# Embedding gather, pairwise dot products and a small MLP: all ten small tables looked up from the first group on, units turned five blocks ahead, a ring of five

## Chip, cores, metric

One core of a Trainium2 chip (trn2). The metric is device time in microseconds (us) of one execution of the program.

## What is computed

For 2048 samples a row is taken from each of 26 tables of 128 columns (five have 1000 rows, twelve 1250, eight 12500, one 125000), and with the sample's own vector the 27 vectors are multiplied with each other. The 351 products of different vectors and the vector itself go through three layers.

```
e = stack([tbl_f[ids[:, f]] for f in range(26)], axis=1)     # 2048 x 26 x 128
all_emb = concatenate([r_bottom_output[:, None, :], e], axis=1)
gram = einsum('bfd,bgd->bfg', all_emb, all_emb)
z = gram[:, TRIU_I, TRIU_J]                                  # 351 pairs
h = concatenate([z, r_bottom_output], axis=1)
h = maximum(h @ W_top1 + b_top1, 0)                          # 479 x 512
h = maximum(h @ W_top2 + b_top2, 0)                          # 512 x 256
y = h @ W_top3                                               # 256 x 1
```

## The kernel before, in words

The samples stand in 16 tiles of 128, each tile in 4 blocks of 32: 64 blocks, b = 0 to 63. XT holds the vectors of 17 blocks (KEPT), one sample after the other, features along the free axis and the 128 columns on the partitions, as the gram matmuls need them. Its columns come in three ways.

**Gathered tables.** Sixteen tables are fetched by POOL with indirect DMAs (L445) of 128 rows. A *unit* is four of them, 16 tables for the 32 samples of one block. They land in X, a ring of RING = 4 units. A unit is then turned: PE transposes it against the identity into xt_ps and ACT copies it to XT (L459, L694), or, for the units in BY_DMA, ACT splits the words into two planes of 16 bits (L872, split_words), SP starts a transposing DMA (L337, turn) and ACT moves the result to XT (L706). POOL issues unit n when unit n - RING has been turned by PE (xt_full) or split by ACT (planes_ready).

**Looked-up (hot) tables.** The ten smallest tables are held in SBUF in chunks of 128 rows, five tables of 8 chunks and five of 10, each split into two parts that fp32r holds (tab; ACT writes the first part, L916, DVE the second, L798). DVE compares ids with row numbers and gives one-hot columns (L731), with some shared by ACT in groups 0 and 1 (L993, L996), into ONEHOTS = 6 buffers of two chunks. PE multiplies them with the table (L498, two matmuls a chunk), and ACT places the result in XT (place_hot, L883). It is done for a *group* of blocks at once: TAKEN = 8, 9, 9, 10, 9, 10, 9 blocks. The lookups of group n + 1 are cut into slices that run beside the blocks of group n (slice_of). place_hot for a new group waits until XT's slots are free (gram_full). Group 0 is looked up in a head, before block 0.

**Only six tables in group 0.** In group 0 the other four small tables are gathered: tiles 0 and 1 have an extra unit each, (t, None), so there are 66 units. Their pieces are loaded and split in the first six blocks (load_late, LATE_PIECES).

**The gram.** For each sample a matmul of 27 by 26 over XT (L476), 32 a block; the profile records each as two matmuls and two weight loads. DVE turns a tile's grams into Z and folds them (L739, L747, L752), PE transposes those into zt_ps (L512), then come layer 1 (L527, L530; two tiles together, in mlp), layer 2 (L575) and on DVE layer 3.

**PE's order.** After the head, blocks 0 to 15 and block 54 go through step(b), where lookups and the gram stand in turn, in runs of 16 samples, or lookups, half the gram, a piece of the MLP, the other half; blocks 16 to 53 go in pairs, half_tile(b); last_blocks() writes out the rest. ACT's step(b) waits for lookups (place_hot), makes the planes of the units of block b + AHEAD (2), and moves the units of block b + 1. SP's queue holds, in one order, the loads of table pieces, ids, bottom vectors and weights, and the turning DMAs. All semaphore counts are constants.

## Time and profile before

| | |
|---|---|
| Runs | 592.45 us median of 3 (592.26 to 592.88) |
| Profiled execution | 594.2 us, its span from first to last instruction 592.5 us |
| Mean granted TensorE clock | 0.816 |
| PE busy | 414.2 us (70%), 5840 matmuls |
| DVE, ACT busy | 241.7 us (41%), 203.4 us (34%) |
| POOL busy | 261.3 us (44%), 264 gathers |
| DMA | 42.88 MB, 72 GB/s on the mean |

A span is from the first to the last instruction. PE's busy time counts matmuls; weight loads (PEld) run beside them. "issue" in a chain or a wait is time in which the engine waited for nothing that the profile shows. L numbers are lines of the kernel.

### The profile page before, as it was taken

The page shows a single profiled execution, that of the slowest core. Times are in us where ns is not written, and L with a number is a line of the kernel's source. Part 1 is how long each engine was busy: PE and PEld are TensorE (multiplying, and loading weights), DVE is VectorE, ACT ScalarE, POOL GpSimd, SP SyncE. Part 2 cuts the span into 40 slices and gives each one's busy share as a digit, 9 for nine tenths or more (in the row PEclk, how much of TensorE's full clock was granted, in tenths as well). Part 3 has the DMA queues.
Part 4 walks back from the last instruction along what each step waited for, and adds up shares of the span by engine and source line. Part 5 has one row for each costly group of instructions (what it writes and reads, how often), then busy time and mean ns, then how long its engine had stood idle before and what let it go on. Part 6 is the DMA issues. An engine that isn't in the chain of part 4 may idle for free.

```text
span 592.5 us, 13649 instructions
## 1 busy us (share of the span) xinstructions
PE 414.2 (70%) x5840; PEld 355.7 (60%) x5840; DVE 241.7 (41%) x720; ACT 203.4 (34%) x349; POOL 261.3 (44%) x274
## 2 busy tenths in 40 slices
PE   3488777889564946835875767669457885758797
PEld 3386666777454935625764556457446774646686
DVE  5495646654261712432610742225334244230222
ACT  3364442223241514160413442152144252334022
POOL 6645646655643344072315442450453253653420
PEclk9888789899875969675966876698678787868799
DMA  6363442112434234080403431440353233331110
GB/s 201 110 195 91 137 147 68 41 39 49 103 71 84 43 67 85 13 154 23 56 19 72 79 85 28 90 68 14 73 97 66 50 72 65 72 72 38 32 25 2
DMA packets 64203, 42.88 MB, mean 72 GB/s; under 512 B 48784, under 2 KB 56464, under 8 KB 64016
## 3 DMA queue, kind: packets, MB, share of 16 engines
q1 hardware_dynamic: 55024, 24.38, 19.5%
q0 software_dynamic: 8448, 17.32, 12.4%
q8 instruction: 46, 0.75, 0.5%
q10 hardware_dynamic: 672, 0.33, 0.2%
q14 instruction: 13, 0.11, 0.1%
HBM read 31.24 MB, written 0.01 MB: 53 GB/s over the span
## 4 chain that ended last, share of the span: by engine, by line
PE 61%; issue 25%; DVE 5%; another core or an unknown queue 4%; DMA 2%; ACT 2%; SPq 0%; ACTq 0%; DVEq 0%
PE hot_ps L498 20%; PE gram_ps L476 15%; PE h_ps L530 8%; PE xt_ps L498 6%; PE h_ps L575 6%; PE h_ps L527 3%; DVE onehot L731 2%; PE xt_ps L459 2%; PE zt_ps L512 1%; DVE tab L798 1%; DMA turned<-planes 1%; DMA rows_sb<-in_rows_dram 1%; DVE Z L739 1%; DVE h L788 0%
## 5 line engine op out<-in xcount | busy, mean ns | idle before, releaser
L445 POOL DMA_INDIRECT X<-in_table_dram,rows_sb x264 | 259.9, 984 | 306.8 <-ACT planes L872 186.6
L731 DVE TENSOR_SCALAR onehot<-ids_wide,row_value 128x288 fp32r<-128x288 int16 (+2 forms) x575 | 178.7, 379 | 69.6 <-PE hot_ps L498 29.5
L476 PE MATMUL gram_ps<-XT 128*27 128x26 f32 x4096 | 100.1, 203 | 146.7 <-issue 142.2
L476 PEld LDWEIGHTS gram_ps<-XT 128*27 128x27 f32 x4096 | 71.2, 116 | 181.5 <-issue 175.2
L498 PE MATMUL hot_ps<-onehot,tab 128*128 128x288 f32 (+2 forms) x948 | 159.2, 325 | 22.7 <-issue 14.0
L498 PEld LDWEIGHTS hot_ps<-onehot,tab 128*128 128x128 f32 x948 | 146.8, 211 | 26.4 <-issue 24.0
L883 ACT COPY XT<-hot_ps 128x288 f32<-128x288 f32 (+2 forms) x66 | 40.0, 657 | 127.7 <-PE hot_ps L498 81.0
L706 ACT COPY XT<-turned 128x512 int16<-128x512 int16 x82 | 65.1, 876 | 21.5 <-DMA turned<-planes 14.8
L779 DVE COPY stage_sb<-zt_ps 128x384 f32<-128x384 f32 x15 | 8.4, 557 | 123.4 <-PE zt_ps L512 121.2
L908 ACT ACTIVATE stage_sb<-h_ps,b_sb 128x256 f32<-128x256 f32 (+1 forms) x33 | 13.3, 454 | 125.0 <-PE h_ps L530 115.2
L530 PE MATMUL h_ps<-stage_sb,w_sb 128*128 128x256 f32 (+3 forms) x192 | 51.4, 410 | 0.0
L530 PEld LDWEIGHTS h_ps<-stage_sb,w_sb 128*128 128x128 f32 (+1 forms) x192 | 40.6, 220 | 7.0
L872 ACT COPY planes<-X 128x1024 int16<-128x1024 int16 x41 | 44.6, 1089 | 0.0
L575 PE MATMUL h_ps<-w_sb,stage_sb 128*128 128x256 f32 x128 | 41.6, 479 | 2.5 <-DVE h L788 2.1
L739 DVE STREAM_TRANSPOSE Z<-gram_ps 128x832 f32<-128x832 f32 x16 | 16.8, 1047 | 59.5 <-PE gram_ps L476 38.1
L498 PE MATMUL xt_ps<-onehot,tab 128*128 128x320 f32 (+1 forms) x232 | 39.5, 324 | 0.0
L788 DVE TENSOR_TENSOR h<-h_ps,vec_sb 128x256 f32<-128x256 f32 x16 | 6.7, 418 | 78.3 <-PE h_ps L575 58.4
L498 PEld LDWEIGHTS xt_ps<-onehot,tab 128*128 128x128 f32 x232 | 36.6, 204 | 0.3
L575 PEld LDWEIGHTS h_ps<-w_sb,stage_sb 128*128 128x128 f32 x128 | 29.1, 241 | 10.3 <-DVE h L788 4.2
L694 ACT COPY XT<-xt_ps 128x512 f32<-128x512 f32 x23 | 14.0, 607 | 57.6 <-PE xt_ps L459 54.8
L527 PE MATMUL h_ps<-bottomT,w_sb 128*128 128x256 f32 (+1 forms) x64 | 23.2, 449 | 0.0
L459 PE MATMUL xt_ps<-ident,X 128*128 128x128 f32 x100 | 18.2, 307 | 3.1 <-ACT XT L689 2.3
(54 smaller groups left out, 144.3 us busy)
## 6 DMA issues: line engine op xcount, KB each, us to landing
stage_sb<-in_hot_dram SPq DMA_DIRECT2D x20, 256.0 KB
X<-in_table_dram,rows_sb POOLq DMA_INDIRECT x264
ids_wide<-in_hot_ids_dram SPq DMA_DIRECT2D x8, 360.0 KB
ids_wide<-in_hot_ids_dram SPq DMA_DIRECT2D x4, 400.0 KB
bottomT<-in_bottom_t_dram SPq DMA_DIRECT2D x8, 128.0 KB
w_sb<-in_w_dram SPq DMA_DIRECT2D x1, 1024.0 KB
turned<-planes SPq DMA_TRANSPOSE x41
stage_sb<-in_hot_dram SPq DMA_DIRECT2D x5, 128.0 KB
```

Source lines behind the costliest of these rows:

```text
L445: pool.indirect_dma_start(X[:, n % RING, k, :], None, table, bass.IndirectOffsetOnAxis(idx[:, column:column + 1], 0)).then_inc(gathered[n ...
L459: mm = pe.transpose(xt_ps[:, P * k:P * (k + 1)], X[:, n % RING, k, :], ident[:])
L476: mm = pe.matmul(gram_ps[PAD * q:PAD * q + SLOTS, group // GROUPS_PER_BANK, at:at + NG], sample, sample[:, 1:SLOTS], start=True, stop=True)
L498: mm = pe.matmul(hot_bank(i)[:, 0:width(n)], tab[u][:, part, D * c:D * (c + 1)], onehot[p % ONEHOTS][:, c - BITES[u][h], 0:width(n)], star ...
L527: pe.matmul(h1_bank(g, c), w1_sb[:, len(CHUNKS), P * c:P * (c + 1)], bottomT[:, bottom:bottom + count, :], start=True, stop=False)
L530: mm = pe.matmul(h1_bank(g, c), w1_sb[0:k, j, P * c:P * (c + 1)], ZT[g % 2][0:k, j, 0:count, :], start=False, stop=(j == len(CHUNKS) - 1))
L575: mm = pe.matmul(h2_ps[:, 0:N2], h1T[:, c, P * (t % 2):P * (t % 2 + 1)], w2_sb[:, c, :], start=(c == 0), stop=(c == C1 - 1))
L706: moved = copy(words[:, b % KEPT, :, 0:ALWAYS, h].rearrange("d s (k f) -> d s k f", f=FOUR), turned[:, slot, h::2, :].rearrange("d k (s f) ...
L731: compared = dve.tensor_scalar(onehot[p % ONEHOTS][:, c - BITES[u][h], 0:width(n)], ids_wide[:, k, 0:width(n)], row_value[:, c:c + 1], Non ...
L739: dve.transpose(Z[:].rearrange("p g (b m) -> p g b m", b=2), gram_ps[:, :, 0:NG * GROUPS_PER_BANK].rearrange("p b (m g) -> p g b m", g=NG) ...
L872: act.copy(planes[:, k % TURNED, :, :, :], X[:, n % RING, :, :].bitcast(i16).rearrange("p k (d h) -> p k h d", h=2)).then_inc(planes_ready, 1)
L883: placed = act.copy(XT[:, at, :, hot_slot(u)], hot_bank(i)[:, columns].rearrange("d (b s) -> d b s", s=PAD))
```

## The change

All ten small tables are looked up for group 0 too, in the head; no extra units are left (64 units, 256 gathers), nor late pieces. The ring has five units. Unit b + 5 (LEAD) is turned in step b: PE turns units 0 to 4 inside the head (HEAD_TURNS gives the table after which each is turned) and units 5 to 11 in the pairs, DMAs turn units 12 to 59 (before, those of blocks 16 to 56), and PE again 60 to 63. All blocks up to 55 go in pairs, half_tile; step is gone from PE, and the gram of a pair is one run with its waits ahead of it. The third lookup bank is used from group 2 on, not 3. The seven groups stay. On DVE a piece's comparisons stand before its split, and the clearing of gram_ps moves from its start to the end of the head. The tail is written out anew.

```diff
-ALWAYS = 16
-SOMETIMES = 4
-HOT = TABLES - ALWAYS
-HOT_BASE = HOT - SOMETIMES
+GATHERED = 16
+HOT = TABLES - GATHERED
...
-TILE_COLUMNS = BLOCKS * (1 + ALWAYS // FOUR)
+TILE_COLUMNS = BLOCKS * GATHERED // FOUR
...
-RING = 4
+RING = 5
 TURNED = 2
-AHEAD = 2
...
-LAST = BLOCKS * (TILES - 2)
-HOTS = [HOT_BASE] + [HOT] * (GROUPS - 1)
-THIRD = 3
+UNITS = BLOCKS * TILES
+LAST = UNITS - 2 * BLOCKS
+THIRD = 2
...
-TURN_FROM, TURN_TO = 16, LAST + 1
-BY_DMA = [n for b in range(TURN_FROM, TURN_TO) for n in UNITS_OF[b]]
+LEAD = 5
+HEAD_TURNS = {2: 0, 4: 1, 5: 2, 7: 3, 8: 4}
+TURN_FROM, TURN_TO = 12, UNITS - BLOCKS
+BY_DMA = list(range(TURN_FROM, TURN_TO))
...
         @block.sync
...
-            for q in range(STAGES, FIRST_PIECE[HOT_BASE]):
+            for q in range(STAGES, FIRST_PIECE[HOT]):
                 load_piece(q)
...
-            load_late(0)
             load_high_ids(1)
-            for b in range(1, SPLIT_STEPS):
-                load_late(b)
...
-            for b in range(2 * BLOCKS, TILES * BLOCKS):
+            for b in range(min(STARTS[1], TURN_FROM - LEAD), LAST):
...
-                turn_units(b)
+                if b + LEAD in BY_DMA:
+                    turn(b + LEAD)
...
         @block.tensor
...
-            def step(b):
-                t, j = b // BLOCKS, b % BLOCKS
-                if t >= 2 and (t % 2 == 1 or j > 0):
-                    lookups(*slice_of(b))
-                    gram(b, 0, 1)
-                    mlp(t, j)
-                    gram(b, 1, RUNS)
-                    transposes(UNITS_OF[b + 1])
-                else:
-                    for run in range(RUNS):
-                        lookups(*slice_of(b, run, run + 1))
-                        gram(b, run, run + 1)
-                    transposes(UNITS_OF[b + 1][:-1])
-                    mlp(t, j)
-                    transposes(UNITS_OF[b + 1][-1:])
-
             def half_tile(b):
 
                 t, j = b // BLOCKS, b % BLOCKS
                 lookups(*slice_of(b))
+                if b + LEAD < TURN_FROM:
+                    transposes(b + LEAD)
                 lookups(*slice_of(b + 1))
-                gram(b)
-                gram(b + 1)
+                gram(b, 2)
                 mlp(t, j)
                 mlp(t, j + 1)
+                if b + 1 + LEAD < TURN_FROM:
+                    transposes(b + 1 + LEAD)
...
-            for u in range(HOT_BASE):
+            for u in range(HOT):
                 lookups(0, PRODUCTS[0][u], PRODUCTS[0][u + 1])
-                if u == 2:
-                    transposes(UNITS_OF[0][:1])
-                if u == 4:
-                    transposes(UNITS_OF[0][1:])
-            for b in range(TURN_FROM):
-                step(b)
-            for b in range(TURN_FROM, LAST - 2, 2):
+                if u in HEAD_TURNS:
+                    transposes(HEAD_TURNS[u])
+            for b in range(0, LAST, 2):
                 half_tile(b)
-            step(LAST - 2)
             last_blocks()
...
         @block.vector
...
-            dve.memset(gram_ps[:], 0.0).then_inc(pads_zero, 1)
-            dve.wait_ge(rows_loaded, 16)
...
-            for q in range(FIRST_PIECE[HOT_BASE]):
-                split_second(q)
+            for q in range(FIRST_PIECE[HOT]):
+                if q == FIRST_PIECE[1]:
+                    dve.wait_ge(rows_loaded, 16)
...
                 for p in asked_of(q):
                     one_hot(p)
+                split_second(q)
+            dve.memset(gram_ps[:], 0.0).then_inc(pads_zero, 1)
...
         @block.scalar
...
-                split_words(UNITS_OF.get(b + AHEAD, []))
+                split_words(b + LEAD)
...
-                for q in LATE_PIECES[PER_STEP * b:PER_STEP * (b + 1)]:
-                    split_first(q)
-                moves(b + 1)
+                if b + LEAD < TURN_FROM:
+                    move(b + LEAD)
+                if b + LEAD - 1 in BY_DMA:
+                    move(b + LEAD - 1)
```

PE's queue from the last lookups of the head to blocks 2 or 3, before (128x256 are lookups of group 0, 128x288 of group 1, 27x26 the gram, xt_ps<-ident,X a unit turned by PE):

```order
L498 MATMUL hot_ps<-onehot,tab 128x256 x20
L498 MATMUL hot_ps<-onehot,tab 128x288 x11
L476 MATMUL gram_ps<-XT 27x26 x16
L498 MATMUL hot_ps<-onehot,tab 128x288 x11
L476 MATMUL gram_ps<-XT 27x26 x16
L459 MATMUL xt_ps<-ident,X 128x128 x4
L498 MATMUL hot_ps<-onehot,tab 128x288 x11
L476 MATMUL gram_ps<-XT 27x26 x16
L498 MATMUL hot_ps<-onehot,tab 128x288 x12
L476 MATMUL gram_ps<-XT 27x26 x16
```

and in the changed kernel:

```order
L468 MATMUL hot_ps<-onehot,tab 128x256 x20
L468 MATMUL hot_ps<-onehot,tab 128x288 x22
L428 MATMUL xt_ps<-ident,X 128x128 x4
L468 MATMUL hot_ps<-onehot,tab 128x288 x23
L447 MATMUL gram_ps<-XT 27x26 x64
L428 MATMUL xt_ps<-ident,X 128x128 x4
L468 MATMUL hot_ps<-onehot,tab 128x288 x22
L428 MATMUL xt_ps<-ident,X 128x128 x4
L468 MATMUL hot_ps<-onehot,tab 128x288 x23
L447 MATMUL gram_ps<-XT 27x26 x64
```

Where 11 lookups and a gram of 16 samples took turns, two slices of lookups, with a unit's turn between them, now stand before one gram of 64.

ACT's queue where the first planes are made, before (planes<-X is a unit's split, XT<-turned its move, XT<-hot_ps a placed table; this is blocks 14 to 16):

```order
L883 COPY XT<-hot_ps 128x288
L872 COPY planes<-X 128x1024
L896 COPY XT<-bottomT 128x32
L896 COPY XT<-bottomT 128x96
L694 COPY XT<-xt_ps 128x32x16
L883 COPY XT<-hot_ps 128x288
L872 COPY planes<-X 128x1024
L706 COPY XT<-turned 128x32x16 x2
L883 COPY XT<-hot_ps 128x288
L872 COPY planes<-X 128x1024
L883 COPY XT<-hot_ps 128x288
L706 COPY XT<-turned 128x32x16 x2
```

and in the changed kernel (blocks 7 to 10):

```order
L818 COPY XT<-hot_ps 128x288
L807 COPY planes<-X 128x1024
L818 COPY XT<-hot_ps 128x288
L807 COPY planes<-X 128x1024
L641 COPY XT<-turned 128x32x16 x2
L818 COPY XT<-hot_ps 128x288
L807 COPY planes<-X 128x1024
L818 COPY XT<-hot_ps 128x288
L641 COPY XT<-turned 128x32x16 x2
L818 COPY XT<-xt_ps 128x288
L807 COPY planes<-X 128x1024
L831 COPY XT<-bottomT 128x128
```

The first planes stand seven blocks earlier, and between two of them there is the same work as before.

PE's queue from the last lookups to block 59, before:

```order
L498 MATMUL xt_ps<-onehot,tab 128x288 x2
L498 MATMUL hot_ps<-onehot,tab 128x288 x16
L476 MATMUL gram_ps<-XT 27x26 x16
L575 MATMUL h_ps<-w_sb,stage_sb 128x256 x4
L476 MATMUL gram_ps<-XT 27x26 x16
L459 MATMUL xt_ps<-ident,X 128x128 x4
L476 MATMUL gram_ps<-XT 27x26 x32
L575 MATMUL h_ps<-w_sb,stage_sb 128x256 x4
L476 MATMUL gram_ps<-XT 27x26 x32
L512 MATMUL zt_ps<-ident,folded 128x128 x2
L512 MATMUL zt_ps<-ident,folded 95x128
L476 MATMUL gram_ps<-XT 27x26 x32
```

and in the changed kernel:

```order
L468 MATMUL hot_ps<-onehot,tab 128x288 x18
L447 MATMUL gram_ps<-XT 27x26 x64
L547 MATMUL h_ps<-w_sb,stage_sb 128x256 x8
L447 MATMUL gram_ps<-XT 27x26 x64
L484 MATMUL zt_ps<-ident,folded 128x128 x2
L484 MATMUL zt_ps<-ident,folded 95x128
L428 MATMUL xt_ps<-ident,X 128x128 x4
L499 MATMUL h_ps<-bottomT,w_sb 128x256
L502 MATMUL h_ps<-stage_sb,w_sb 128x256 x3
L499 MATMUL h_ps<-bottomT,w_sb 128x256
L502 MATMUL h_ps<-stage_sb,w_sb 128x256 x3
L447 MATMUL gram_ps<-XT 27x26 x64
```

Block 54's gram, cut in two before, is part of a run of 64; the turns of the units 57 to 59 are gone from PE and two second layers moved forward.

## Rows read from the trace of the kernel before

**Rows 1.** The page's chain of work that ended last, by engine.
```profile
PE 61%; issue 25%; DVE 5%; another core or an unknown queue 4%; DMA 2%; ACT 2%; SPq 0%; ACTq 0%; DVEq 0%
```

**Rows 2.** Busy time by stage: head, blocks 0-7, 8-15, 16-53, the rest.
```profile
core 0: us, PE busy (x) PEld busy (x) DVE busy (x) ACT busy (x) POOL busy (x), PEclk, DMA share, GB/s
0.00:39.78 39.78, 19.44 (x109) 18.10 (x109) 23.20 (x66) 17.43 (x34) 25.14 (x33) 0.91 0.54 160
39.78:98.33 58.55, 46.30 (x731) 40.61 (x732) 35.37 (x106) 25.63 (x53) 31.91 (x32) 0.88 0.43 126
98.33:167.13 68.80, 50.64 (x757) 43.07 (x755) 31.79 (x92) 16.10 (x28) 40.37 (x42) 0.92 0.25 57
167.13:537.48 370.35, 252.11 (x3412) 216.32 (x3409) 139.11 (x425) 128.23 (x203) 148.75 (x152) 0.76 0.33 64
537.48:592.50 55.02, 45.76 (x841) 37.60 (x839) 12.21 (x33) 16.00 (x33) 15.10 (x16) 0.91 0.11 26
```

**Rows 3.** Waits: us in total, times, longest.
```profile
POOL X L445 <- ACT planes L872: 186.6, 20, 18.4
...
PE gram_ps L476 <- issue: 142.2, 209, 1.9
...
PEld gram_ps L476 <- ACT XT L706: 0.8, 3, 0.5
```

**Rows 4.** PE's timeline, blocks 26 to 30: start, us, engine, line.
```profile
275.80 4.40 PE L498 MATMUL hot_ps<-onehot,tab 128*128 128x288 f32 x20
...
282.24 1.30 PE L476 MATMUL gram_ps<-XT 128*27 128x26 f32 x128
...
286.84 0.88 PE L498 MATMUL xt_ps<-onehot,tab 128*128 128x288 f32 x4
...
291.86 0.55 PE L476 MATMUL gram_ps<-XT 128*27 128x26 f32 x43
...
301.74 0.91 PE L476 MATMUL gram_ps<-XT 128*27 128x26 f32 x57 [0.47 <-issue]
...
308.19 1.41 PE L498 MATMUL hot_ps<-onehot,tab 128*128 128x288 f32 x8
```

**Rows 5.** The gathers (L445) in three grams: POOL busy (count), granted clock.
```profile
282.24:283.54 1.30, 0.00 (x0) 1.00 0.00 0
291.86:302.58 10.72, 6.38 (x7) 0.70 0.41 86
474.12:478.36 4.24, 1.89 (x2) 0.86 0.26 56
```

**Rows 6.** PE's timeline: lookups of two neighbouring blocks in the old step.
```profile
121.69 2.88 PE L498 MATMUL hot_ps<-onehot,tab 128*128 128x288 f32 x20
...
128.59 2.88 PE L498 MATMUL hot_ps<-onehot,tab 128*128 128x288 f32 x20
```

**Rows 7.** PE's timeline: first lookups of pairs 46 and 48.
```profile
469.10 3.25 PE L498 MATMUL hot_ps<-onehot,tab 128*128 128x288 f32 x22
...
483.55 1.15 PE L498 MATMUL xt_ps<-onehot,tab 128*128 128x288 f32 x6
```

**Rows 8.** DVE's comparisons from 27.2 to 37.7 us: busy, mean ns, idle before.
```profile
L731 DVE TENSOR_SCALAR onehot<-ids_wide,row_value 128x256 fp32r<-128x256 int16 x23 | 7.0, 362 | 0.0
```

**Rows 9.** Timeline of the head: POOL's 16th gather, ACT, DVE, first ids of group 1.
```profile
24.52 0.94 POOL L445 DMA_INDIRECT X<-in_table_dram,rows_sb  x1 [0.30 <-issue]
...
26.11 0.66 ACT L883 COPY XT<-hot_ps 128x256 f32<-128x256 f32 x1 [7.48 <-remote]
...
27.23 0.69 DVE L798 TENSOR_TENSOR tab<-stage_sb,tab 128x512 fp32r<-128x512 f32 x1 [5.40 <-issue]
...
38.98 5.52 DVE L731 TENSOR_SCALAR onehot<-ids_wide,row_value 128x288 fp32r<-128x288 int16 x19 [1.27 <-issue]
```

**Rows 10.** PE's timeline, blocks 54 to 56.
```profile
537.94 2.27 PE L498 MATMUL hot_ps<-onehot,tab 128*128 128x288 f32 x16
...
540.49 2.00 PE L575 MATMUL h_ps<-w_sb,stage_sb 128*128 128x256 f32 x8
...
554.25 0.96 PE L476 MATMUL gram_ps<-XT 128*27 128x26 f32 x64 [0.46 <-DVE Z L739]
```

More of the change, by code:

```diff
@@ L38 @@
 BITE = 2
-RUNS = 2
-SPLIT_STEPS = 6
 GROUPS_PER_BANK = 16
@@ L102, in features @@
 def features(hot, gathered):
-    return [1 + f for f in gathered + hot[HOT_BASE:]] + [0] + [1 + f for f in hot[:HOT_BASE]]
+    return [1 + f for f in gathered] + [0] + [1 + f for f in hot]
 def pair_row(a, b):
@@ L434, in _ @@
             pool.wait_ge(idx_head_ready, 1)
-            for n, (t, j) in enumerate(UNITS):
-                if n == UNITS_OF[BLOCKS][0]:
+            for n in range(UNITS):
+                if n == BLOCKS:
                     pool.wait_ge(idx_ready, 1)
@@ new lines, in gram @@
+            def gram(b, count=1):
+                t, j = b // BLOCKS, b % BLOCKS
+                n = GROUP_OF[b + count - 1]
+                if b == 0:
+                    pe.wait_ge(pads_zero, 1)
+                pe.wait_ge(xt_moved, b + count)
+                if STARTS[n] in range(b, b + count):
+                    pe.wait_ge(hot_placed, FIRST[n + 1])
+                if j == 0:
+                    pe.wait_ge(bottom_placed, t + 1)
+                    wait(pe, z_ready, t)
+                for pos in range(PAD * j, PAD * (j + count)):
@@ L1053 @@
     host = {
-        "table": _np.concatenate([tables[f] for f in listed], axis=0),
+        "table": _np.concatenate([tables[f] for f in rest], axis=0),
         "rows": _np.concatenate([starts, columns], axis=1),
```

228 lines of the change are left out of this document (83 added, 145 removed).

## The prediction

> **What bounds the kernel now.** I read the chain first: 61% of it is PE, 25% "issue", time in which PE runs nothing and the profile shows nothing that it waits for [rows 1]. So PE sets the end, and a quarter of the span is a hole inside its own stream. The table by stage says where the time goes [rows 2]: 39.8 us before block 0, 127.3 us for blocks 0 to 15 (58.55 + 68.80), 370.35 us for blocks 16 to 53, 55.0 us for the last ten. Blocks 0 to 15 run the old step (lookups and gram cut into runs of 16 samples or whole blocks); 16 to 53 run two blocks at a time (half_tile): 19 pairs at 370.35/19 = 19.5 us, 9.7 us a block, against 6.9 us for a block in the old step once it is warm [rows 6].
>
> The waits name the place of the hole: 142.2 us of PE's idle time stand before gram matmuls, by "issue" [rows 3]. Two neighbouring pairs show what it depends on [rows 4]. Blocks 26 and 27: the gram's 128 records run in 1.30 us, and the pair takes 286.84 - 275.80 = 11.0 us. Blocks 28 and 29: the same gram starts at 291.86 with 43 records at once, then drips, and lets go only at 301.74; the pair takes 21.3 us. The reader is to see the third view beside it [rows 5]: in the fast gram POOL issues no gather, in the slow one it is busy 6.4 of 10.7 us (7 gathers; one takes 0.94 us and the pause before it 0.30 [rows 9], 1.25 us with both), and where only two gathers fall into the gram it takes 4.2 us; that pair takes 14.5 us [rows 7]. **A run of tiny matmuls drips as long as POOL issues gathers, and runs free when POOL stops.** A lookup run in the same burst isn't slowed: it has few instructions per microsecond. The granted clock falls in the drip (0.70 against 1.00 [rows 5]), which makes the layers behind it slower too. POOL's gathers come in bursts of eight because ACT makes the planes of both units of a pair within the pair's lookups: POOL's longest wait is for ACT's planes [rows 3].
>
> By the Trainium skill (SBUF — State Buffer, Who interferes with whom) only DVE and GpSimd share ports, and TensorE never waits for anyone there. By that rule a gather would cost the gram nothing; the trace has a slow gram beside every burst and a fast one without, so the coupling, whatever path it takes, is priced from rows, and the rule is a rival below.
>
> **The change, part by part.** The sum goes against the profiled span of 592.5 us (the execution took 594.2; the median of the runs shown is 592.45, 1.75 us less), as the start of four stages.
>
> *Head, up to the first lookup of the next group.* Four tables of ten chunks are looked up here that were gathered for blocks 0 to 7 (eight gathers go) and split later: 40 chunks more than the 50. DVE is the slowest engine there: from 27.23 to 37.71 it finished 26 chunks with no idle time (23 compared by DVE [rows 8], 3 by ACT; the end is the next row's start less its idle time, 38.98 - 1.27 [rows 9]), 0.40 us a chunk. 40 x 0.40 = +16.1. The ring of five lets POOL issue 20 gathers at once for 16. In this trace DVE stood for 5.40 us and ACT for 7.48 us and both came back only when the last of the 16 gathers was over (24.52 + 0.94 = 25.46, ACT at 26.11, DVE at 27.23 [rows 9]), although the matmuls they wait for show as done before; four more gathers push that by 4 x 1.25 = +5.0. The turns and gathers of units 5 to 9, which now lie in the head, run beside DVE: +1 for what they delay. The clearing of the gram banks moves from a place where DVE waits to the end of the head, and comparison now stands before split; each is under a microsecond, of opposite sign: 0. Together **+22**, to about 62 us. Bounds: +15 if the fifth unit delays nothing and the ids of group 1, for which DVE waited 1.27 us [rows 9], are there; +32 if the 40 chunks go at the head's mean pace, 39.78/50 = 0.80 us [rows 2].
>
> *Blocks 0 to 15, now eight pairs.* Gone: the extra units, the late splits, the runs of 16. Pairs 0, 2 and 4: their gathers are started by PE's own turns, one unit after the first block's lookups and one at the pair's end, so POOL issues eight in a row, 10 us; the gram can't end before the burst does, then 1.3 us of gram and the turn: 12 us each, 36. Pair 6: ACT makes the planes of unit 12 inside it, three units in a burst, 15 + 1.5 = 16.5. Pair 8: as pairs 26 (a group starts, ACT must wait for the gram of this pair before it can go on, so no burst), 11.0 us less the two first-layer steps that tile 2 lacks (from the gram's end, 282.24 + 1.30, to 286.84: 3.3 [rows 4]): 8. Pairs 10, 12, 14: 19.5 to 20 each: 60. Together 120.5 against 127.3: **-7**. Bounds: 145 (+18), if the first pairs already take the 19.5 of the others, pairs 6 and 8 too less the layers; 105 (-22), if half of the bursts come in two fours (14.5 us a pair [rows 7]).
>
> *Blocks 16 to 53.* Same pairs on PE. ACT still makes a unit's planes in the step whose lookups release them, and POOL still issues a unit one ring later: planes of unit b+5 start unit b+10 where planes of b+2 started b+6. So each burst stands where it stood. What moving five blocks ahead takes away is gram's wait for a unit that came by DMA: 0.8 us in the whole run [rows 3]. What hides the unit's way is the pair before it, now as then. SP issues the transposing DMAs behind the loads of ids as before. **0**; -8 to +4, since a phase can slip by one burst.
>
> *Last ten blocks.* POOL has issued its last gather when pair 54 begins (it was still issuing at the end of pair 54 and beside the last tiles), pair 54 is whole, and PE turns four units in place of seven. Pair 54: 2.7 of lookups (537.48 [rows 2] to 537.94 + 2.27), 1.3 of gram, twice 2.0 of second layer: 8 us, where the stage took 16.8 to 554.25 [rows 10]: -9. Behind it 38.2 us remain. PE is idle in 9.3 us of the stage's 55.0 [rows 2], most of it ahead of 554; what drips behind it and two turns go: -3, an estimate. **-12**; -15 to -7 (DVE's fold and the moves can show up again between the shorter pieces).
>
> Sum: +22 - 7 + 0 - 12 = **+3**, a span of about 596, and a median of about 596: 592.45 + 3.5, with the terms unrounded (22.1, -6.8, 0, -11.8).
>
> **Rivals.**
> (a) *PE's releases in the head hang on the bursts.* The rows of the head say that DVE and ACT wait as long as POOL issues; with five more units turned inside the head POOL is busy in nearly all of it, and DVE, with six one-hot buffers, stands in each burst. Then the 40 chunks go at 0.80 us: +32 for +22, and 606; with first pairs at their upper bound up to 620. For it: the 7.48 us wait. Against: from 27.2 to 37.7 DVE's comparisons had no idle time before them [rows 8], though units 4 and 5 were gathered beside them. Chance 0.17.
> (b) *Faster: the bursts fall apart.* In pairs 0 to 6 the two units are started by two turns a lookup apart, and with a deeper ring POOL has time between them. If the first four pairs take 11 us, as one without a burst, and pairs 10 to 14 the 14.5 of two fours, blocks 0 to 15 take 4 x 11 + 8 + 43.5 = 95.5, -32 for -7: 571; with only half of that 584. It decides when POOL pauses before each gram, that is when the second turn retires late. Chance 0.17.
> (c) *Faster: the head is cheaper.* Its lower bound (+15), the pairs as forecast: 589. It decides if DVE resumes at 27 us and not at 32. Chance 0.18.
> (d) *The skill's rule*: gathers don't touch PE, the dripping has another cause that goes with the form, and all eight first pairs take the 11.0 us of rows 4: 88 for 120.5, 564. Only the case of blocks 26 and 27 speaks for it, and there POOL is still. Chance 0.03.
>
> **How the numbers follow.** A measurement of this kernel tells apart about 0.2%, 1.2 us: same is 591.3 to 593.6. Forecast 0.45 (its own range 590 to 604, most of it above 593.6; 0.38 slower, 0.05 same, 0.02 faster), (a) 0.17 slower, (b) 0.17 and (d) 0.03 faster, (c) 0.18 (0.13 faster, 0.04 same, 0.01 slower). Faster 0.35, same 0.09, slower 0.56. The range that leaves out one in ten on each side takes in (c), most of (a) and the milder half of (b): 579 to 611.
>
> **What would show each step.** First lookup of group 1 at 60 to 64 us (40 before), with ACT and DVE standing until about 31 us. Block 16's lookups at 180 to 186 us (167 before). Pairs 16 to 52 again near 370 us, gram beside 8 gathers near 10 us and free beside none. From pair 54 to the end 43 us (55 before) at a full clock. PE's lookups: 80 records more. Wrong would be: a middle part that moved by more than 8 us (the bursts changed places), a head over 68 (rival a), or first pairs under 12 us on the mean with POOL pausing before each gram (rival b).

## The result and the profile after

| | before | after |
|---|---|---|
| median of ten runs each, on the same chips | 592.87 us (592.2 to 601.0) | 617.53 us (614.58 to 623.36) |
| ratio | | 1.0399, 95% interval 1.0351 to 1.0448: slower |
| profiled execution, its span | 594.2 us, 592.5 us | 612.15 us, 610.3 us |

The ratios of this document compare only executions in the faster of two states that the chip has, the medians and ranges take in all of them; an interval is wide where few executions of the kernel before were in that state.

The forecast was 596, its range 579 to 611. The sign is right, the size is not: 617.5 lies outside. The profiled execution of the changed kernel is faster than all ten, so 5.4 us of the median stand in no row below.

The chain of work that ended last, by engine, on the page of the changed kernel:

```profile
PE 61%; issue 25%; DVE 6%; another core or an unknown queue 4%; DMA 2%; ACT 1%; SPq 0%; ACTq 0%; DVEq 0%
```

Nearly the same shares as before [rows 1]. Busy time by stage, changed kernel (head, blocks 0 to 7, 8 to 15, 16 to 53, the rest; columns as in rows 2):

```profile
0.00:59.91 59.91, 34.32 (x200) 31.17 (x201) 39.83 (x114) 30.79 (x61) 40.19 (x48) 0.89 0.57 163
59.91:118.98 59.07, 42.14 (x723) 39.28 (x723) 31.78 (x94) 21.80 (x41) 32.85 (x35) 0.83 0.32 92
118.98:197.41 78.43, 53.17 (x732) 45.93 (x727) 28.55 (x88) 25.75 (x39) 30.84 (x32) 0.74 0.32 59
197.41:565.32 367.91, 246.32 (x3410) 213.22 (x3409) 139.54 (x429) 128.08 (x203) 149.18 (x152) 0.79 0.34 66
565.32:610.30 44.98, 39.34 (x829) 33.11 (x827) 12.03 (x33) 14.07 (x30) 0.00 (x0) 1.00 0.04 8
```

| stage | before [rows 2] | forecast | after | after less forecast |
|---|---|---|---|---|
| head | 39.78 | 61.9 | 59.91 | -2.0 |
| blocks 0 to 15 | 127.35 | 120.5 | 137.50 | **+17.0** |
| blocks 16 to 53 | 370.35 | 370.4 | 367.91 | -2.4 |
| the last ten | 55.02 | 43.2 | 44.98 | +1.8 |
| span | 592.50 | 596.0 | 610.30 | +14.3 |

Three stages came as forecast. One did not: PE's eight pairs in blocks 0 to 15. Waits of the changed kernel (us in total, times, longest), which answer to rows 3:

```profile
POOL X L414 <- ACT planes L807: 213.5, 23, 18.4
...
PE gram_ps L447 <- issue: 144.1, 196, 1.9
...
DVE onehot L666 <- DMA ids_wide<-in_hot_ids_dram: 63.0, 8, 23.5
```

The drip of the gram, its matmuls going a few at a time with pauses between them, is there as before (144.1 us for 142.2 [rows 3]). But it has moved. The gram's groups of the page's form, for blocks 0 to 15 before and after, then for blocks 16 to 53 before and after (busy, mean ns, idle before):

```profile
L476 PE MATMUL gram_ps<-XT 128*27 128x26 f32 x1024 | 23.4, 195 | 28.0 <-issue 24.2 <-DVE Z L739 2.5 <-ACT XT L694 1.0
L447 PE MATMUL gram_ps<-XT 128*27 128x26 f32 x1024 | 24.0, 209 | 41.6 <-issue 41.5
L476 PE MATMUL gram_ps<-XT 128*27 128x26 f32 x2436 | 67.0, 208 | 113.9 <-issue 113.9
L447 PE MATMUL gram_ps<-XT 128*27 128x26 f32 x2432 | 60.9, 207 | 102.7 <-issue 102.6
```

In blocks 0 to 15 PE stands 13.6 us longer in front of gram matmuls, while its busy time there is about the same (95.3 us for 96.9): all of the 10.2 us that the stage lost to the kernel before is drip.

New is the third line of the waits: DVE waits 63.0 us for the ids of a new group. DVE's timeline beside blocks 16 and 17, where the lookups of the next group begin, shows one of the eight:

```profile
205.89 0.68 DVE L666 TENSOR_SCALAR onehot<-ids_wide,row_value 128x320 fp32r<-128x320 int16 x2 [8.03 <-DMA ids_wide<-in_hot_ids_dram]
```

PE's timeline of pair 10, in the stage that missed the forecast, and under it POOL's gathers within its gram (busy, count, granted clock, share and rate of DMA):

```profile
127.77 2.88 PE L468 MATMUL xt_ps<-onehot,tab 128*128 128x288 f32 x20
130.49 2.79 PE L468 MATMUL hot_ps<-onehot,tab 128*128 128x288 f32 x20
133.22 0.71 PE L447 MATMUL gram_ps<-XT 128*27 128x26 f32 x31
135.10 0.24 PE L447 MATMUL gram_ps<-XT 128*27 128x26 f32 x2 [1.18 <-issue]
...
146.46 1.17 PE L447 MATMUL gram_ps<-XT 128*27 128x26 f32 x79 [0.52 <-issue]
...
152.26 1.01 PE L468 MATMUL hot_ps<-onehot,tab 128*128 128x288 f32 x5
```

```profile
133.22:147.63 14.41, 8.49 (x9) 0.62 0.51 108
```

The reader is to see three parts of a pair: 5.5 us of lookups, a gram of 14.41 us in which nine gathers fall, and 4.6 us of layers: 24.5 us in all. A *burst* is a run of gathers that POOL issues one after the other; that of this pair has twelve, and the granted clock in the gram is 0.62.

In the head the standstill is as forecast. The timelines of POOL (its 20th gather), ACT and DVE, to be read beside rows 9, where ACT came back at 26.11 and DVE at 27.23:

```profile
27.18 0.66 ACT L818 COPY XT<-hot_ps 128x256 f32<-128x256 f32 x1 [11.68 <-remote]
28.69 1.11 POOL L414 DMA_INDIRECT X<-in_table_dram,rows_sb  x1 [0.30 <-issue]
...
32.81 1.14 DVE L666 TENSOR_SCALAR onehot<-ids_wide,row_value 128x256 fp32r<-128x256 int16 x4 [3.82 <-PE hot_ps L468]
```

ACT got one release at 27.18, in the burst; DVE worked without a stop only from 32.81 on, 5.6 us later than before, three microseconds after the last gather of the burst.

### The profile page after: what moved, and what is told of

It is laid out like the page before. It is cut to its first block, busy times and chain, and to the rows that moved or that the text cites. A ratio compares the mean times of both kernels' runs of the same rounds, so it can differ in the third digit from the quotient of the medians.

```text
span 610.3 us, 13801 instructions
## 1 busy us (share of the span) xinstructions
PE 415.3 (68%) x5884; PEld 362.7 (59%) x5884; DVE 251.7 (41%) x756; ACT 220.5 (36%) x373; POOL 253.1 (41%) x266
## 3 DMA queue, kind: packets, MB, share of 16 engines
q0 software_dynamic: 8192, 16.79, 12.1%
## 4 chain that ended last, share of the span: by engine, by line
PE 61%; issue 25%; DVE 6%; another core or an unknown queue 4%; DMA 2%; ACT 1%; SPq 0%; ACTq 0%; DVEq 0%
PE hot_ps L468 20%; PE gram_ps L447 14%; PE h_ps L502 7%; PE xt_ps L468 7%; PE h_ps L547 6%; PE h_ps L499 3%; DVE onehot L666 3%; PE zt_ps L484 2%; DVE tab L733 1%; DMA ids_wide<-in_hot_ids_dram 1%; PE xt_ps L428 1%; DMA stage_sb<-in_hot_dram 1%; DVE h L723 1%; DVE Z L674 0%
## 5 line engine op out<-in xcount | busy, mean ns | idle before, releaser
L414 POOL DMA_INDIRECT X<-in_table_dram,rows_sb x256 | 251.7, 983 | 304.0 <-ACT planes L807 213.5
L666 DVE TENSOR_SCALAR onehot<-ids_wide,row_value 128x288 fp32r<-128x288 int16 (+2 forms) x611 | 189.8, 378 | 126.0 <-DMA ids_wide<-in_hot_ids_dram 63.0
L468 PE MATMUL hot_ps<-onehot,tab 128*128 128x288 f32 (+2 forms) x972 | 163.0, 327 | 41.6 <-issue 18.3
L447 PE MATMUL gram_ps<-XT 128*27 128x26 f32 x4096 | 91.8, 205 | 145.2 <-issue 144.1
L468 PEld LDWEIGHTS hot_ps<-onehot,tab 128*128 128x128 f32 x972 | 151.6, 214 | 47.2 <-issue 42.2
L818 ACT COPY XT<-hot_ps 128x288 f32<-128x288 f32 (+3 forms) x68 | 40.7, 648 | 132.4 <-PE hot_ps L468 61.9
L641 ACT COPY XT<-turned 128x512 int16<-128x512 int16 x96 | 76.0, 874 | 22.4 <-DMA turned<-planes 18.1
L807 ACT COPY planes<-X 128x1024 int16<-128x1024 int16 x48 | 52.2, 1086 | 0.0
L468 PE MATMUL xt_ps<-onehot,tab 128*128 128x288 f32 (+1 forms) x288 | 48.1, 320 | 0.9 <-issue 0.9
L468 PEld LDWEIGHTS xt_ps<-onehot,tab 128*128 128x128 f32 x288 | 44.4, 203 | 1.5 <-issue 1.2
L818 ACT COPY XT<-xt_ps 128x288 f32<-128x288 f32 (+4 forms) x22 | 12.4, 631 | 38.2 <-PE xt_ps L468 38.2
```

What stands on the lines that cost most here:

```text
L414: pool.indirect_dma_start(X[:, n % RING, k, :], None, table, bass.IndirectOffsetOnAxis(idx[:, column:column + 1], 0)).then_inc(gathered[n ...
L447: mm = pe.matmul(gram_ps[PAD * q:PAD * q + SLOTS, group // GROUPS_PER_BANK, at:at + NG], sample, sample[:, 1:SLOTS], start=True, stop=True)
L468: mm = pe.matmul(hot_bank(i)[:, 0:width(n)], tab[u][:, part, D * c:D * (c + 1)], onehot[p % ONEHOTS][:, c - BITES[u][h], 0:width(n)], star ...
L641: moved = copy(words[:, b % KEPT, :, 0:GATHERED, h].rearrange("d s (k f) -> d s k f", f=FOUR), turned[:, slot, h::2, :].rearrange("d k (s ...
L666: compared = dve.tensor_scalar(onehot[p % ONEHOTS][:, c - BITES[u][h], 0:width(n)], ids_wide[:, k, 0:width(n)], row_value[:, c:c + 1], Non ...
L807: act.copy(planes[:, k % TURNED, :, :, :], X[:, n % RING, :, :].bitcast(i16).rearrange("p k (d h) -> p k h d", h=2)).then_inc(planes_ready, 1)
```

## The experiments

Twelve kernels ran. Two theories were on trial: **the drip** (a gram beside gathers of POOL doesn't go on until they end) and **the late ids** (a wait that the prediction had not seen). The kernels without gathers, a_plain and a_poolwork were run once each, profiled; what they compute is not the result that is asked for.

### The drip: is it the gathers?

**a_nogather**, the changed kernel without the gathers of blocks 10 to 63:

```diff
-                for k in range(FOUR):
+                for k in range(FOUR if n < 2 * RING else 0):
```

> The changed kernel without the gathers of blocks 10 to 63: the four gathers of each are left out, and planes and turns use the rows that the ring holds from the first ten units. All else is as it was. Theory drip: gram's idle time by issue falls from 144.1 us to under 25, each pair takes 9 to 12.5 us, blocks 16 to 53 take 190 to 235 us for 368 at a granted clock near 1.00, and the whole about 430 to 470 us. Rival, the form of the pair makes the gram slow whatever POOL does (by the Trainium skill, page SBUF — State Buffer, section Who interferes with whom, gathers don't touch TensorE): pairs stay at 17 us or more and the time above 580.

Measured: 401.09 us. Of 4096 gram matmuls the page shows 0.9 us of idle time, for 145.2 in the changed kernel:

```profile
L447 PE MATMUL gram_ps<-XT 128*27 128x26 f32 x4096 | 42.1, 193 | 0.9 <-ACT XT L818 0.9
```

The drip theory holds, and more: the time fell below the 430 to 470 forecast. Leaving out all but forty gathers takes 211 of the kernel's 612 us away, though POOL is never the engine that the chain names.

**b_nogather**, the same for the kernel before:

```diff
-                for k in range(FOUR):
+                for k in range(FOUR if n < 12 else 0):
```

> The kernel before the change without the gathers behind its first twelve units (blocks 0 to 9 and their two extra units): the gathers are left out, the ring's first rows are used again. Beside a_nogather (401.09 us) it gives the worth of the change with the gathers' coupling away. Theory: the change's own work is the longer head, about +16 to +20, and it saves the cut grams, late splits and extra turns in blocks 0 to 15 and in the last ten, 15 to 25; so this one takes 395 to 412. Rival: the form of the first sixteen blocks is itself better by the 10 us that the changed kernel lost there (137.5 for 127.3): then it takes under 390.

Measured: 368.74 us, 32 less than a_nogather. The theory's 395 to 412 fell. The rival's number came, but not for its reason. By stage (head, blocks 0 to 15, 16 to 53), first of b_nogather, then of a_nogather:

```profile
0.00:39.27 39.27, 19.91 (x109) 18.11 (x109) 23.05 (x66) 17.40 (x34) 24.73 (x33) 0.83 0.54 161
39.27:138.83 99.56, 87.45 (x1485) 78.02 (x1486) 63.73 (x197) 41.84 (x80) 25.26 (x26) 0.95 0.31 81
138.83:323.27 184.44, 180.41 (x3420) 168.79 (x3409) 133.39 (x425) 128.31 (x203) 0.00 (x0) 1.00 0.45 76
```

```profile
59.76:138.56 78.80, 73.40 (x1450) 69.66 (x1450) 55.16 (x182) 46.91 (x79) 2.28 (x3) 0.96 0.34 75
138.56:354.44 215.88, 189.71 (x3410) 176.39 (x3409) 134.25 (x429) 127.98 (x203) 0.00 (x0) 0.93 0.38 66
```

With the gathers out, blocks 0 to 15 are better by 21 us (78.80 for 99.56), and blocks 16 to 53 worse by 31.4 (215.88 for 184.44), with DVE waiting 51.4 us for ids. The 21 us aren't the form of the pair alone: b_nogather's shorter head leaves 26 of its 48 gathers beside blocks 0 to 15, where a_nogather has 3, and its first three pairs of blocks still drip. From block 8 to 15, where neither has a gather, it is 43.5 us for 40.8.

**What in a gather does it?** Two kernels put something else in its place. **a_plain**: a plain transfer issued by POOL. **a_poolwork**: POOL computes, and nothing moves.

```diff
+                    else:
+                        pool.dma_start(X[:, n % RING, k, :], table[P * column:P * (column + 1), :]
+                                       ).then_inc(gathered[n % RING], 16)
```

> The changed kernel in which each gather of blocks 10 to 63 is a plain transfer issued by POOL to the same place: 128 neighbouring rows of the table (65 KB, other rows than the reference takes) in place of 128 looked-up ones. Same bytes, same number of transfers on a queue of POOL; what is gone is the building of a list of 128 addresses in software. Theory A, the list building by POOL (0.94 us each) makes the gram drip: the grams run in 1.3 to 2 us and the time is 395 to 430. Theory B, the traffic (65 KB each, 128 rows of 512 B) makes it drip: grams beside them still take 8 us and more, the time over 500.

```diff
+                    else:
+                        wait(pool, pooled, FOUR * (n - 2 * RING) + k)
+                        pool.iota(X[:, n % RING, :, :].bitcast(i32), pattern=[[P, FOUR], [1, D]], base=0,
+                                  channel_multiplier=1).then_inc(pooled, 1)
```

> The changed kernel in which each gather of blocks 10 to 63 is a computing instruction on POOL (it counts numbers into the unit's 128 x 512 places; the gathered rows are left out) and nothing is transferred. Theory A' , POOL being busy with any work makes the gram drip: pairs beside it stay at 17 us and more. Theory B', only gathers do: the grams run in 1.3 us beside a busy POOL, and the time is 395 to 430, a_nogather's 401, unless POOL's work is so long that ACT waits for it.

Measured: 412.47 and 414.69 us. The page's groups, POOL's and the gram's, of a_plain and of a_poolwork:

```profile
L419 POOL DMA_DIRECT2D X<-in_table_dram x216 | 127.9, 598 | 170.5 <-ACT planes L811 154.6
...
L451 PE MATMUL gram_ps<-XT 128*27 128x26 f32 x4096 | 41.9, 192 | 0.9 <-ACT XT L822 0.9
```

```profile
L421 POOL IOTA X<- 128x512 int32 x216 | 128.8, 596 | 171.6 <-ACT planes L815 149.8
...
L454 PE MATMUL gram_ps<-XT 128*27 128x26 f32 x4096 | 42.4, 193 | 0.9 <-ACT XT L826 0.9
```

In both the gram never waits, although POOL is busy beside it: of the 30 grams of 128, 17 of either kernel have POOL at work inside, up to all of it, and none takes over 1.62 us. a_plain moves the same 16.79 MB in the same 8192 packets on the same queue as the changed kernel. So neither POOL's being busy nor the bytes make the gram drip; only the indirect transfer does, which takes 0.98 us of POOL where a plain one takes 0.60. What in it does so (reading 128 row numbers, how it makes 128 addresses of them, or that its rows lie apart in the table where a_plain's are neighbours) no run here tells. The plain transfers also go faster one after the other, so fewer microseconds of a burst can meet a gram.

### Gathers moved beside lookups and layers

**a_gate**: POOL waits for the gram of the pair before it issues the pair's eight gathers. **b_gate**: the same in the kernel before, from block 22 on.

```diff
+                wait(pool, gram_full, n - n % 2 - 2 * LEAD + 2)
                 for k in range(FOUR):
```

> The changed kernel with one wait more on POOL: the gathers of the two units that follow a pair are issued only after that pair's gram. Theory drip (a gram beside gathers runs as long as POOL issues, 10 to 14 us, and in 1.3 us beside none): every burst then lies beside layers and lookups, a pair takes 11 to 13.5 us where it took 19.4, and blocks 16 to 53 take 210 to 260 us where they took 368: about 470 to 510 in all. Rival, lookups and layers drip as well when a burst lies beside them: pairs stay at 18 us or more and the time within 20 us of 617. Rival, gathers then come too late: PE waits for xt_moved or ACT for gathered, which would show as waits on DMA in front of planes, 16 us a pair.

```diff
+                c = BLOCKS * t + (j or 0)
+                if c >= TURN_FROM + 6:
+                    pool.wait_ge(gram_full, c - c % 2 - 4)
                 for k in range(FOUR):
```

> The kernel before the change with the same wait on POOL from block 22 on (gathers of a pair's two next units only after the pair's gram), the ring of four and the lead of two blocks kept. Theory drip: pairs from 20 on take 11 to 14 us where they took 19.5: 592.5 - 17 x 6 to 8 = 455 to 490 us. With a lead of only two blocks the gathers of pair b+4's units must land within the pair behind: if that is too short, ACT waits for gathers (X) in front of planes and a pair takes 15 to 17 us, about 520 to 550. Rival, the gram drips for another reason: within 5 us of 592.5.

| | median | ratio to the kernel before |
|---|---|---|
| a_gate | 505.86 us | 0.8477 (0.8306 to 0.8649) |
| b_gate | 503.06 us | 0.8462 (0.8345 to 0.8578) |

One wait takes 15% away. Blocks 16 to 53 take 283.0 us in a_gate (170.45 to 453.43) for 367.9, and 278.1 in b_gate:

```profile
164.85:442.98 278.13, 219.66 (x3412) 193.80 (x3409) 141.71 (x425) 128.61 (x203) 147.70 (x147) 0.86 0.44 84
```

A pair is 14.6 to 14.9 us, not the 11 to 14 that I gave; a timeline below shows where the rest lies in one pair. The rival of dripping lookups and layers is out by the times; of the other, gathers that come too late, neither kernel has a wait of ACT for gathers in front of planes. But the changed kernel still isn't ahead, though it is gated from the start and b_gate only from block 22's unit on, and DVE waits 55.4 us for ids in a_gate.

### The late ids

SP issues its transfers in one order. The loads of ids stand at the same place of SP's loop as before, between transposing DMAs that each wait for ACT's planes. Before, the DMA ahead of them was of a unit whose planes ACT had made two blocks earlier; with the lead of five it is of one that ACT makes in this very block. So the ids are asked for two blocks later. **a_ids** puts them back:

```diff
-            for b in range(min(STARTS[1], TURN_FROM - LEAD), LAST):
-                n = GROUP_OF[b]
-                if b == STARTS[n] and n + 1 < GROUPS:
+            for b in range(STARTS[1] - 2, LAST):
+                n = GROUP_OF[b + 2]
+                if b + 2 == STARTS[n] and n + 1 < GROUPS:
                     load_low_ids(n + 1)
                 if b + LEAD in BY_DMA:
                     turn(b + LEAD)
-                if b == STARTS[n] + 2 and n + 1 < GROUPS:
+                if b == STARTS[n] and n + 1 < GROUPS:
                     load_high_ids(n + 1)
```

> The changed kernel with SP's two loads of ids per group two blocks earlier among the transposing DMAs, where they stood in time before the change. Theory late ids: DVE's 63.0 us of waits for ids_wide were behind those loads; they fall to under 10 us, the pairs that begin a group (14.94 us of lookups in pairs 16 and 44) get their lookups in 5 to 6 us, and the median falls from 617.5 by 5 us or more, towards 600 to 612. Rival, the drip alone decides: the waits for ids go, but the time comes back as gram that drips (POOL's burst is then still under way when the gram starts), and the median stays within 3 us of 617.5.

Measured: a median of 626.65 us beside one of 601.89 for the kernel before; the ratio is 1.0436 (1.0122 to 1.0750), where the changed kernel has 1.0399. Its waits:

```profile
PE gram_ps L447 <- issue: 168.0, 237, 1.9
...
DVE onehot L666 <- DMA ids_wide<-in_hot_ids_dram: 4.4, 2, 3.9
```

63.0 us of waits for ids are down to 4.4, and the drip is up by 24 us, as the rival says: a lookup that comes earlier would only bring the gram into the burst earlier. But the profiled execution, 630 us, is this kernel's longest run, so the 24 us are an upper end, and the times don't decide: no gain is shown, and an interval this wide would hide the 5 us (0.8%) that my theory asked for. **a_ids_nogather** asks the same without gathers:

> a_nogather with SP's loads of ids two blocks earlier (the gathers of blocks 10 to 63 are left out, as there). In a_nogather DVE waited 51.4 us for ids and blocks 16 to 53 took 215.9 us, where the kernel before without gathers took 184.4. Theory: the late loads of ids are the whole of that difference: 182 to 190 us for blocks 16 to 53, and 401.1 falls to 366 to 375, the time of b_nogather (368.7) or a little less or more. Rival: the lead of five itself costs in the middle (moves and planes in other steps), then the middle stays over 200 us.

Measured: 364.62 us, a little under the 366 to 375 expected. Blocks 0 to 15, and 16 to 53:

```profile
60.89:135.51 74.62, 71.50 (x1450) 67.68 (x1450) 55.81 (x183) 46.95 (x79) 2.50 (x3) 1.00 0.38 85
135.51:318.00 182.49, 180.34 (x3411) 168.53 (x3409) 134.12 (x429) 128.38 (x203) 0.00 (x0) 1.00 0.45 76
```

182.49 us for a_nogather's 215.88 and b_nogather's 184.44: the late ids are the whole of the difference in the middle. PE is busy in 180.3 of the 182.5 us at a granted clock of 1.00: here PE alone sets the time. And **a_ids_gate**, both edits:

> The changed kernel with both edits: POOL's wait for the pair's gram, and SP's loads of ids two blocks earlier. In a_ids the waits for ids went and gram's idle time rose in their place; in a_gate 55.4 us of waits for ids stood. Theory (the late ids cost nothing while the drip covers them, and cost their wait once it is gone): DVE's waits for ids under 10 us and the median 20 to 40 us below a_gate's 505.9, 465 to 485. Rival: the burst that is gated lies beside the next lookups, and a shorter lookup only moves the next gram into the burst, so it stays within 8 us of 505.9.

Measured: 484.82 us, 0.8192 (0.8146 to 0.8237) of the kernel before. It beats both kernels, and a_gate and b_gate as well. The ids' cost, 21 us by the medians and 17 by the ratios (2.85% of 592; a_gate's interval leaves 7 to 27), comes out once the drip no longer covers them. Its blocks 16 to 53:

```profile
168.26:436.51 268.25, 215.88 (x3410) 189.76 (x3409) 144.53 (x429) 129.00 (x203) 147.78 (x153) 0.90 0.44 89
```

That is 14.1 us a pair where the same work without gathers takes 182.49 / 19 = 9.6. PE's and POOL's timelines of one pair tell where the rest is:

```profile
252.52 3.51 PE L469 MATMUL hot_ps<-onehot,tab 128*128 128x288 f32 x24
255.87 1.74 PE L469 MATMUL xt_ps<-onehot,tab 128*128 128x288 f32 x12
257.54 0.41 PE L448 MATMUL gram_ps<-XT 128*27 128x26 f32 x12
259.12 0.22 PE L448 MATMUL gram_ps<-XT 128*27 128x26 f32 x2 [1.17 <-issue]
260.54 1.65 PE L448 MATMUL gram_ps<-XT 128*27 128x26 f32 x114 [1.20 <-issue]
262.12 1.22 PE L500 MATMUL h_ps<-bottomT,w_sb 128*128 128x256 f32 x2
```

```profile
249.30 0.94 POOL L415 DMA_INDIRECT X<-in_table_dram,rows_sb  x1 [3.83 <-PE gram_ps L448]
...
258.04 0.95 POOL L415 DMA_INDIRECT X<-in_table_dram,rows_sb  x1 [0.30 <-issue]
262.96 1.30 POOL L415 DMA_INDIRECT X<-in_table_dram,rows_sb  x1 [3.97 <-ACT planes L808]
```

The 36 lookups lie wholly inside the burst and take 5.09 us, with no idle time, the same 5.09 us as in a_ids_nogather: they aren't held. The last gather ends at 258.99; the gram lets go at 260.54 and ends at 262.19; the next burst begins 0.8 us behind. So the round is a burst of 9.7 us, 1.5 us until the gram goes, its remaining 1.7 and 0.8 to the next burst: 13.7 us, more than the 9.6 that PE needs for its own work. In this pair the gathers are the bound, through the gram; that they are in all pairs is not shown, and the next run speaks against it.

**a_ids_gate_half** tries to shorten that round: PE signals each block of the gram, and POOL waits for the first.

```diff
-                wait(pool, gram_full, n - n % 2 - 2 * LEAD + 2)
+                wait(pool, gram_full, n - n % 2 - 2 * LEAD + 1)
...
-                mm.then_inc(gram_full, count)
+                    if pos % PAD == PAD - 1:
+                        mm.then_inc(gram_full, 1)
```

> a_ids_gate with PE signalling each block of the pair's gram as it ends, and POOL waiting for the first of the two: the burst begins some 0.65 us sooner. In a_ids_gate a gated burst began 0.7 to 0.8 us behind the gram's end, lasted 9.8 us, and the next gram let go 2.5 to 3 us behind its last gather: pairs of 13.5 us on the mean, set by that ring. Theory: each of some 22 such pairs is 0.3 to 0.65 us shorter, 484.8 falls to 470 to 478. Rival: the burst now meets the second half of its own gram, which then drips for the whole burst: over 520.

Measured: 0.8148 (0.8109 to 0.8188) of the kernel before, runs of 480.46 to 499.44 us. The interval overlaps a_ids_gate's: no gain is shown, the theory's 470 to 478 fell, and the rival's time over 520 as well. Two of PE's waits, which are 20.3 and 54.5 us in a_ids_gate:

```profile
PE hot_ps L470 <- DVE onehot L668: 32.0, 22, 3.0
PE gram_ps L448 <- issue: 28.5, 37, 1.9
```

The gram's idle time halved and the time stayed: lookups that wait for DVE's one-hot columns stand in its place. The profiled execution, 498.34 us, is one of the two longest of five, so this is a hint and not a measure; what bounds a pair behind the gate stays open.

### The head

**a_ids_gate_head** makes POOL pause after eight gathers:

```diff
+                elif n >= 2:
+                    pool.wait_ge(hot_full, (1, 3, 5)[n - 2])
```

> As a_ids_gate, and in the head the gathers of units 2, 3 and 4 each wait for a lookup that is done (first, third, fifth table) in place of following each other at once. Theory: PE's releases to ACT and DVE come late in the head as long as POOL issues (ACT idle 11.68 us until 27.18 in the changed kernel), so with POOL pausing after eight gathers ACT and DVE go on by about 15 us and the first lookup of group 1 comes at 50 to 56 us where it came at 59.9. Rival: the head is bound by DVE's and ACT's work on 90 chunks and the release merely shifts, then it stays at 58 to 61 us.

Measured: 485.33 us, 0.8185 (0.8146 to 0.8225) of the kernel before, the same as a_ids_gate. ACT goes on at 21.68 us, where it stood until 27.18 in the changed kernel and until 32.95 in a_ids_gate, so the release does hang on the burst. But the first lookup of group 1 comes at 61.56, no earlier, and ACT's timeline shows why:

```profile
60.66 0.66 ACT L821 COPY XT<-hot_ps 128x256 f32<-128x256 f32 x1 [15.43 <-remote]
```

The standstill moved from 22 us to the end of the head, where later gathers now lie. The rival's number (58 to 61) came almost, its reason did not.

### The form in blocks 0 to 15

**a_single16** undoes one part: blocks 0 to 15 in the old step, everything else as changed.

```diff
+            def step(b):
+                t, j = b // BLOCKS, b % BLOCKS
+                if t >= 2 and (t % 2 == 1 or j > 0):
+                    lookups(*slice_of(b))
+                    gram(b, 1, 0)
+                    mlp(t, j)
+                    gram(b, 1, 1)
+                else:
+                    for run in range(2):
+                        lookups(*slice_of(b, run, run + 1))
+                        gram(b, 1, run)
+                    mlp(t, j)
+                if b + LEAD < TURN_FROM:
+                    transposes(b + LEAD)
...
-            for b in range(0, LAST, 2):
+            for b in range(16):
+                step(b)
+            for b in range(16, LAST, 2):
                 half_tile(b)
```

> The changed kernel with one part undone: blocks 0 to 15 run the old step (one block at a time, its gram cut into two runs of 16 samples between lookups or layers) in place of eight pairs; tables, ring, lead and ids stay. Theory (a gram of 64 samples meets a burst of eight and drips to its end, cut grams meet less of it): blocks 0 to 15 take 115 to 128 us where they took 137.5, and the median falls to 592 to 608. Rival: the gathers' burst, not the form, sets it, and the old step with lead five drips as much: blocks 0 to 15 at 133 or more, the median over 612.

Measured: 608.60 us, 1.0284 (1.0230 to 1.0339) of the kernel before: 9 us less than the changed kernel by the medians, 7 by the ratios. Blocks 0 to 15, then 16 to 53:

```profile
62.21:191.12 128.91, 99.16 (x1450) 85.51 (x1450) 58.41 (x183) 46.41 (x78) 66.98 (x69) 0.88 0.32 79
191.12:565.73 374.61, 250.15 (x3413) 216.74 (x3409) 139.85 (x427) 128.04 (x203) 147.01 (x152) 0.77 0.32 65
```

128.91 us for 137.50, at a clock of 0.88 where the pairs had 0.83 and 0.74, and the gram's idle time in this stage is back at its old size (29.8 us, where the kernel before has 28.0 and the pairs 41.6):

```profile
L452 PE MATMUL gram_ps<-XT 128*27 128x26 f32 x1024 | 26.0, 197 | 29.8 <-issue 28.1 <-DVE Z L697 1.5
```

Of the 10.2 us that this stage lost to the kernel before, 8.6 are the form of the pair. Both numbers lie a hair outside what I expected (115 to 128, 592 to 608). The ratios say too that the form costs time; the two profiled executions don't, 612.54 us here and 612.15 in the changed kernel. There the 8.6 us come back in a head longer by 2.3 and a middle longer by 6.7 (374.61 for 367.91), in which bursts fell otherwise: pairs 50 and 52 took 42.1 us where they took 37.7. Over the kernel before it is 22 in the head, 2 here and 4 in the middle, less 10 in the tail.

## Why the prediction was right and wrong

**The bound: right.** A quarter of the chain is the gram's drip beside gathers. I had argued it from two neighbouring pairs; a_nogather, a_gate and b_gate show it, and a_plain and a_poolwork narrow it to the indirect transfer. The Trainium skill's rule (SBUF — State Buffer, Who interferes with whom), by which neither POOL's work nor transfers touch TensorE, agrees with those last two (0.9 us of idle time in 4096 matmuls) and not with gathers (145.2 us). Rival (d) read that rule as 564 us; the pairs took 17.2 us on the mean, and it is out. My reason why a lookup is spared ("it has few instructions per microsecond") no run tests; the runs show only that it is spared.

**The head: right**, 59.9 for 61.9, by its terms: DVE's steady work began 5.6 us later (5.0 forecast), and from 32.81 to 58.16 us 62 chunks went at 0.41 us each (0.40 forecast). Rival (a) wanted 0.80 us a chunk here; it is out.

**Blocks 0 to 15: wrong, +17.0.** The step that failed is the term "-7" for these blocks, which measured +10.2: the bursts' hold on the gram was priced too low in six of the eight pairs, and most in pairs 10 to 14.

| pairs | forecast | measured |
|---|---|---|
| 0, 2, 4 | 12 each, 36 | 11.2, 14.0, 14.8: 40.0 |
| 6 | 16.5 | 19.1 |
| 8 | 8 | 8.8 |
| 10, 12, 14 | "19.5 to 20 each: 60" | 24.5, 23.1, 22.0: 69.6 |

More than half of the miss, 9.6 us, is the last line. 19.5 is the mean over all 19 pairs of the middle, and those hold pairs without a burst (11.0 us) and with half of one (14.5), as the prediction itself said in its first part. A pair with a whole burst stood in the rows: 21.3 [rows 4]. With it the line would have been 64; a burst of twelve, as pair 10 has, costs more still. The other 7.4 us are pairs 0 to 8. In pair 2 the gram lets go here, on PE's and on POOL's timeline of the changed kernel:

```profile
82.99 1.47 PE L447 MATMUL gram_ps<-XT 128*27 128x26 f32 x101 [1.15 <-issue]
```

```profile
71.65 0.94 POOL L414 DMA_INDIRECT X<-in_table_dram,rows_sb  x1 [2.60 <-PE xt_ps L428]
...
80.56 0.94 POOL L414 DMA_INDIRECT X<-in_table_dram,rows_sb  x1 [0.30 <-issue]
```

I had a burst of 10 us, then 1.3 of gram and the turn. The burst began 0.5 us after the pair and ended at 81.50, and the gram was held for another 1.5: the two terms left out are the 2 us between 12 and 14.0. So the gain of 7 us in this stage was a loss of 10. I also set the pairs' 9.7 us a block against 6.9 for a warm block of the old step, from one neighbouring pair of rows; over blocks 8 to 15 that step took 8.6 a block (68.80 / 8). Without gathers the stage is 78.80 us for 99.56, of which the last eight blocks are 2.7; the rest is late splits and extra units that are gone, and gathers that b_nogather still has there. What the pair's form lost beside gathers, 8.6 us, a_single16 shows; how a gram cut in two escapes part of the hold was not measured.

**Blocks 16 to 53: the number right, one sentence wrong.** 367.9 for 370.4. But "SP issues the transposing DMAs behind the loads of ids as before" doesn't hold: a lead of five makes each DMA ahead of the loads wait for planes two blocks later, and DVE waits 63.0 us. That the stage came out as forecast is in part luck: gram's idle time fell from 113.9 to 102.7 us there, and these waits filled the place. a_ids removes the wait and shows no gain. Without gathers the same wait costs 33 us, behind the gate 17 to 21. I priced the queue by its order and not by what each entry waits for.

**The last ten blocks: right**, 44.98 for 43.2, at a granted clock of 1.00, with no gather.

**What stays open**: why the median lies 5.4 us above the profiled run. The late ids were a candidate; a_ids shows no gain, but its interval would hide one of 5 us. Open too is what in an indirect transfer holds the gram, and what bounds a pair behind the gate.

The change as a whole: with gathers as they were, +20 us of head and +10 of pairs against -10 of tail and -2 in the middle. With gathers gated and ids early it lies 16 to 18 us under b_gate (0.8192 for 0.8462; 484.8 for 503.1): 107.8 us for blocks 0 to 15 where b_gate takes 126.8, and 49.7 for 61.7 in the tail. This is not the worth of the change alone, since b_gate's wait begins only with the unit of block 22; a kernel before with its gathers gated from the start was not run. Without gathers and with the ids early the two stand at 364.6 and 368.7 us, so beside the drip the change is worth little either way.

## What to carry to other kernels

If many tiny instructions of one engine take ten times as long beside another engine's bursts, try first to move the bursts by one wait: here `POOL waits for gram` gave 15%, and 18% with the ids early, where a rewrite of the stages lost 4%. When a stall is priced, take the row of the case that will occur (a pair with its whole burst), never a mean over cases with and without it. When a lead grows, write for each queue what every entry now waits for: a load that stands behind a later wait is a later load, and a stall that covers it today can be uncovered by the first repair.

## What the runs showed of the hardware that I had not expected

- An indirect transfer (128 rows of 512 bytes) holds up a run of tiny matmuls on PE; a plain transfer of the same bytes in the same packets does not, nor does POOL's computing: 1.27 to 1.62 us for 128 matmuls, against 4.9 to 21.3 in the changed kernel beside three gathers or more. Large lookups (128x288) inside a burst run on without idle time: 36 in 5.09 us, beside gathers and without them.
- The hold outlasts the burst: 1.5 us from the end of the last gather until the gram runs freely, in pair 2 of the changed kernel and in the pair of a_ids_gate above alike, and 2.3 us in pair 10 (144.16 to 146.46), whose burst had twelve gathers.
- The granted clock follows: 0.74 to 0.79 where the grams drip, 0.90 with the gate, 1.00 without gathers, when PE is busy in 180.3 of 182.5 us. A drip costs twice, in the gram and in what stands behind it: the 22 lookups behind pair 0's gram take 3.14 us at a granted clock of 1.00, those behind pair 2's 4.81 us at 0.62.
